# Moving the layer norm, the softplus, z, the sums and the residual additions to other slots of a hand-written schedule

## The edit

Only constants change. NORM to AFFINE go six slots later. OUT_ADD goes two slots later (the first from slot 15 to 17, which is the next tile), and the OUT_MM and IN_MM that wait for one of these additions are pushed behind it. The softplus from SP_EXP to SP_DELTA and DU go one slot later; SP_ABS stays. Z_MM goes from states 2, 3, 6, 9 to 4, 5, 7, 9. Y_COPY and the sums go one slot earlier.

```
-NORM, MEAN, CENTER = (0, 1, 2, 3), (3, 4, 5, 6), 8
-SQUARE, VARIANCE = (9, 11), (11, 12, 13, 15)
-RSTD, NEWTON, SCALE, AFFINE = 17, 19, 20, 21
+NORM, MEAN, CENTER = (6, 7, 8, 9), (9, 10, 11, 12), 14
+SQUARE, VARIANCE = (15, 17), (17, 18, 19, 21)
+RSTD, NEWTON, SCALE, AFFINE = 23, 25, 26, 27
 OUT_FIRST = (112, 112, 115, 115, 118, 121, 124)
-OUT_MM = ((None,) * 7 + (13,), (16, 16, 18, 19, 19, 21, 22, 24), (27, 28, 31, 31, 32, 34, 35, 37),
-          (41, 42, 44, 45, 47, 48, 50, 51))
-OUT_ADD = (15, 26, 39, 53)
-IN_MM = ((35, 38, 38, 39), (48, 50, 51, 51), (54, 55, 57, 58), (60, 61, 63, 64), (66, 67, 69, 70), (73, 74, 76, 77),
+OUT_MM = ((None,) * 7 + (13,), (18, 18, 19, 19, 21, 21, 22, 24), (29, 30, 31, 31, 32, 34, 35, 37),
+          (42, 43, 44, 45, 47, 48, 50, 51))
+OUT_ADD = (17, 28, 41, 55)
+IN_MM = ((35, 38, 38, 39), (48, 50, 51, 51), (56, 57, 58, 59), (60, 61, 63, 64), (67, 68, 69, 70), (73, 74, 76, 77),
...
-DT_MM, SP_ABS, SP_EXP, SP_ROUND, SP_LN, SP_REST, SP_SUM, SP_DELTA = 15, 1, 1, 3, 5, 4, 6, 7
-DU, DU_TURN, DU_T, DU_COPY = 8, DU_AFTER - 1, DU_AFTER, 15
-Z_MM, Z_TANH, Z_SILU = (2, 3, 6, 9), 12, 14
-Y_COPY, Y_BACK, Y_SKIP, Y_GATE = 4, Y_AFTER - 1, Y_AFTER + 1, 10
-SUMS = {4 + max(ns, 1): (ns,) if ns > 1 else (0, 1) for ns in range(STATE)}
+DT_MM, SP_ABS, SP_EXP, SP_ROUND, SP_LN, SP_REST, SP_SUM, SP_DELTA = 15, 1, 2, 4, 6, 5, 7, 8
+DU, DU_TURN, DU_T, DU_COPY = 9, DU_AFTER - 1, DU_AFTER, 15
+Z_MM, Z_TANH, Z_SILU = (4, 5, 7, 9), 12, 14
+Y_COPY, Y_BACK, Y_SKIP, Y_GATE = 3, Y_AFTER - 1, Y_AFTER + 1, 10
+SUMS = {3 + max(ns, 1): (ns,) if ns > 1 else (0, 1) for ns in range(STATE)}
```

## What the kernel has to compute

```
x  = x + mamba(groupnorm(x))
xn = layernorm over channels * ln_w + ln_b
xin, z = split(xn @ in_proj.T)                 # 1024 and 1024 inner channels
xs = silu(causal depthwise conv, 4 taps(xin))
dt, B, C = split(xs @ x_proj.T)                # 32, 16, 16
delta = softplus(dt @ dt_proj.T + dt_b)
h_t = exp(delta * A) * h_(t-1) + delta * xs * B_t      # 16 states per inner channel
y  = sum over the states of h * C + xs * D
out = (y * silu(z)) @ out_proj.T
```

## The kernel as it stood

| what | value |
|---|---|
| time, median of 3 runs | 5152.26 us (5151.56 to 5165.15) |
| the profiled execution's own time | 5151.01 us |
| its span, first to last instruction | 5149.3 us |
| busy share of the span: PE, DVE, ACT, POOL | 88%, 75%, 66%, 70% |
| granted TensorE clock, mean of the profiled run | 0.969 |
| first scan to the end of the 16 chunks | about 206 to 4,390 us |

### One profiled run, no edit

The page is one execution under the profiler, slowest core; times in us unless marked ns, Lnnn a source line. Parts: engine busy times, 40 slices in busy tenths (PEclk is TensorE's granted clock), DMA queues, the critical chain, the costliest instruction groups (busy, mean ns, idle before and its releaser), DMA issues. The chain is left out here.

```text
span 5149.3 us, 73875 instructions
## 1 busy us (share of the span) xinstructions
PE 4506.6 (88%) x25304; PEld 3299.9 (64%) x25304; DVE 3851.6 (75%) x4157; ACT 3403.2 (66%) x5699; POOL 3582.7 (70%) x3035
## 2 busy tenths in 40 slices
PE   1588989898989898989898989898989898898998
PEld 0366666666666666666666666666666676686786
DVE  3498888888888888888889898888888987212212
ACT  1477777767777777676767777777776775563653
POOL 1288777878787878787878787778787797432322
PEclk9799999999999999999999999999999999999999
DMA  5202020202020202020201111020202020312313
GB/s 214 74 1 83 9 83 9 83 9 81 11 79 13 79 13 79 13 79 13 70 22 55 37 43 50 24 68 19 73 6 84 4 87 9 127 58 98 106 58 114
DMA packets 276891, 288.26 MB, mean 56 GB/s; under 512 B 87376, under 2 KB 166864, under 8 KB 274992
## 3 DMA queue, kind: packets, MB, share of 16 engines
q1 hardware_dynamic: 268080, 266.91, 16.4%
q10 hardware_dynamic: 8448, 16.78, 0.9%
HBM read 246.38 MB, written 37.26 MB: 55 GB/s over the span
## 5 line engine op out<-in xcount | busy, mean ns | idle before, releaser
L743 POOL TENSOR_TENSOR hs<-hs,c_rows 128x512 f32<-128x512 f32 x2048 | 2386.6, 1184 | 577.2 <-DVE hs L690 563.6
L690 DVE TENSOR_TENSOR_SCAN hs<-da,carry,bank 128x512 f32<-128x512 f32 x1152 | 1465.9, 1272 | 254.3 <-issue 130.4
L779 PE MATMUL bank<-b_diag,du_t 128*128 128x128 f32 x9216 | 1260.6, 282 | 373.4 <-DVE hs L690 352.4
L779 PEld LDWEIGHTS bank<-b_diag,du_t 128*128 128x128 f32 x9216 | 1129.4, 194 | 474.7 <-DVE hs L690 348.8
L879 PEld LDWEIGHTS bank<-identity,hs 128*128 128x128 f32 x8192 | 1000.7, 143 | 587.2 <-issue 521.6
L479 ACT ACTIVATE da<-delta,neg_a 128x512 f32<-128x512 f32 x1152 | 824.2, 715 | 590.6 <-DVE hs L690 590.3
L879 PE MATMUL bank<-identity,hs 128*128 128x128 f32 x8192 | 1184.8, 275 | 2.2 <-POOL hs L743 2.2
L690 DVE TENSOR_TENSOR_SCAN hs<-bank,carry,hs 128x512 f32<-128x512 f32 x896 | 1115.6, 1266 | 56.8 <-ACT bank L479 54.0
L479 ACT ACTIVATE bank<-delta,neg_a 128x512 f32<-128x512 f32 x896 | 610.3, 684 | 131.6 <-DVE xs L647 90.0
L842 PE MATMUL bank<-xn,w_in 128*128 128x512 f32 x1024 | 558.3, 628 | 51.3 <-ACT delta L559 51.3
L1049 POOL TENSOR_TENSOR xg_low<-xg,xg_high 128x512 fp32r<-128x512 f32 x192 | 248.2, 1293 | 475.7 <-ACT xg_high L1073 468.1
(11 more groups left out here) (160 smaller groups left out, 5937.8 us busy)
## 6 DMA issues: line engine op xcount, KB each, us to landing
c_rows<-b_and_c_rows SPq DMA_DIRECT2D x256, 256.0 KB, 7.4
xl<-x SPq DMA_DIRECT2D x48, 1024.0 KB, 5.6
b_diag<-b_diagonals SPq DMA_DIRECT2D x144, 256.0 KB, 7.6
b_rows<-b_and_c_rows SPq DMA_DIRECT2D x112, 256.0 KB, 7.1
c_rows<-in_x SPq DMA_DIRECT2D x8, 2048.0 KB, 8.3
xn<-in_x ACTq DMA_DIRECT2D x16, 1024.0 KB, 10.1
xres<-in_x SPq DMA_DIRECT2D x64, 256.0 KB, 3.6
x<-xres SPq DMA_DIRECT2D x64, 256.0 KB, 2.0
```

What stands on the lines that cost most here:

```text
L690: dve.tensor_tensor_scan(state(n), decay, inflow, carry[:, STATE * j + n:STATE * j + n + 1], ALU.mult, ALU.add).then_inc(h_ready, 1)
L743: pool.tensor_tensor(weighted(n), state(n), c_rows[:, n, :], ALU.mult).then_inc(hc_ready, 1)
L779: mm = pe.matmul(x_ps[ring_bank(nn)][:, q * P:(q + 1) * P], du_t[:, jn % 2, q * P:(q + 1) * P], b_diag[:, w, q, :], start=True, stop=True)
```

## On the chip

Change in run time: -1.8%.

| what | before | after |
|---|---|---|
| time, median | 5156.6 us (4 runs, 5151.56 to 5165.15) | 5061.61 us (4 runs, 5061.21 to 5063.64) |
| the profiled execution's own time, its span | 5151.01, 5149.3 | 5063.64, 5061.9 |
| busy share of the span: PE, DVE, ACT, POOL | 88%, 75%, 66%, 70% | 88%, 76%, 67%, 71% |
| granted TensorE clock, mean | 0.969 | 0.979 |

The ratio is 0.982 (95% interval 0.981 to 0.983): 95 us faster, 1.8%. The two profiled executions differ by 87.4 us in span, because that of before was one of its kernel's shorter runs.

The account below looks back on a forecast made before the run. No engine saturated: DVE's waits for late inputs bound most tiles, PE tile 2. Terms -1.0 + 1.1 + 0.6 + 2.6 + 2.1 + 0.3 = 5.7 us a chunk, 86 over fifteen, off 5152.26: 5067 us; range 4960 to 5160, forecast's own 5015 to 5120.

Parts of the forecast that it names:

- Tiles 0 to 2: Norm and first two additions: 11 us of waits go, 11.5 come; tile 2, bound by PE, loses 0.5; together -1.0 a chunk.
- Tile 3: Addition moved to slot 55 shortens the 4.48 us wait of slot 53 by 1.9; later IN_MM returns 0.8: +1.1 a chunk.
- Tile 4: DVE is the bound there, so only the wait for the decay goes: +0.6 us a chunk.
- Tile 5: State 6's scan loses its 2.29 us wait and an earlier Y_COPY gives 0.4 more: +2.6 a chunk.
- Tile 6: Waits of 1.53 (scan), 0.9 (sum) and 1.5 (L637) go; a late DU_TURN costs scan 108 1.0: +2.1 a chunk.
- Tile 7: 1.26 us and the decay wait go, but POOL, DU_TURN and scans 122 and 124 return most: +0.3 a chunk.
- The signs asked for: State 6's scans unwaited in tiles 5 to 7, L605 waiting once 4 to 5 us, L764 at most 5 a chunk.
- Rival 1: DU, late on POOL, holds PE and costs each of eight tiles 1.2 us more: slower, 5210 us; chance 0.13.
- Rival 2: NEWTON's wait in the norm is 5.7 us longer than the walked 8.4, so no gain: 5152 us; chance 0.11.
- Rival 3: Each of four table changes ahead of NEWTON idles ACT another 1.28 us: no change, 5144 us; chance 0.02.
- Rival 4: New waits partly counted twice, so 11 us a chunk goes: faster, 4987 us; chance 0.17.
- Rival 5: The moves do nothing because another wait set each place: 5152 us; chance 0.02.

Follow-up runs that it names:

- z_alone: Kernel before with only z's products moved, from states 2, 3, 6, 9 to 4, 5, 7, 9: 5051.19 us, ratio 0.980.
- norm_sp_back: Kernel after with the norm, the softplus and DU back in their old slots; z, sums and additions stay moved: 5007.83 us, ratio 0.972.
- undo_norm: Kernel after with NORM to AFFINE back in their old slots, all else as changed: 5007.42 us, ratio 0.972.
- undo_adds: Kernel after with OUT_ADD, OUT_MM and IN_MM back in their old places: 5108.73 us, ratio 0.991.
- undo_softplus: Kernel after with the softplus and DU back one slot: 5053.81 us, ratio 0.981.
- undo_sums: Kernel after with Y_COPY and the sums back one slot later, as in before: 5120.9 us, ratio 0.994.
- du_8: Kernel after with only DU back in state 8, the rest of the softplus staying moved: 5055.02 us, ratio 0.981.
- rstd_22: Kernel after with RSTD in slot 22 instead of 23, ahead of the softplus' pair of table changes: 5011.87 us, ratio 0.972.
- undo_z: Kernel after with z's products back in states 2, 3, 6, 9: 5204.4 us, ratio 1.010.

## Review

### Why the prediction was right, and where its steps were not

Forecast 5067 us, measured 5061.61. Per chunk the sum was 5.7 and came to 5.9; by the profiled executions 86 us were forecast and 87.4 measured. The walk's mechanism holds where it can be followed row by row, but that the two sums lie 0.2 apart is in part luck. Taken in this order, z alone takes off 6.5 a chunk (z_alone), the sums and the additions 3.0 more (norm_sp_back), the softplus with DU 0.3 (undo_norm), and the norm puts 3.9 back. The forecast walked by tiles and had none of these sizes; errors of both signs cancel in it.

**Tiles 0 to 2, forecast -1.0, measured -0.8.** The walk along ACT's queue holds almost instruction by instruction. In the fourth chunk scan 17 has ended and scan 18 starts at 1006.62. DVE's waits after it, from its timeline:

```profile
1011.39 1.28 DVE L690 TENSOR_TENSOR_SCAN hs<-da,carry,bank 128x512 f32<-128x512 f32 x1 [1.76 <-ACT da L479]
...
1014.49 1.28 DVE L690 TENSOR_TENSOR_SCAN hs<-da,carry,bank 128x512 f32<-128x512 f32 x1 [0.64 <-ACT da L479]
...
1017.12 1.28 DVE L690 TENSOR_TENSOR_SCAN hs<-da,carry,bank 128x512 f32<-128x512 f32 x1 [0.69 <-PE bank L779]
...
1024.24 0.70 DVE L605 SCALAR_TENSOR_TENSOR bank<-bank,sq 128x512 f32<-128x512 f32 x1 [4.66 <-ACT sq L511]
```

7.75 against a forecast of 8.4, "some at scan 20, most at slot 25". And ACT's:

```profile
1008.96 0.63 ACT L505 ACTIVATE raw<-xn 128x512 f32<-128x512 f32 x1 [3.44 <-issue]
...
1016.21 1.28 ACT L574 ACT_TABLE_LOAD   x1
1017.50 0.72 ACT L574 ACTIVATE sp_e<-sp_e,units 128x512 f32<-128x512 f32 x1
1018.24 1.28 ACT L479 ACT_TABLE_LOAD   x1
...
1020.28 1.28 ACT L509 ACT_TABLE_LOAD   x1
...
1023.57 0.63 ACT L511 ACTIVATE sq<-sq 128x512 f32<-128x512 f32 x1
```

SQUARE's last quarter comes 2.3 after scan 17 (forecast 2.4), the small activations take 7.3 (7.6), the two Ln-and-Exp pairs 8.0 (8.0), and NEWTON starts 17.6 after the scan (18.0). Tiles 0 and 1 together lose 0.5, as forecast; tile 2 loses 0.2 (0.5). The addition of slot 41 does stand behind L647, but that is not what the 0.2 is: undo_norm, with the addition there too, has 31.93, as before, and undo_adds, with it back, 33.12.

But the net of 0.5 hid what is in it. The forecast set 11 us of waits that go against 11.5 that come, as though all belonged to the norm. undo_norm, with all but the norm moved, is 3.4 shorter than before in tiles 0 and 1, and NEWTON hardly waits there. So the other moves gain 3.4 there and the norm's 3.9 takes it all back. The step "L641's 3.0 and L605's 1.8 go" named cures without asking which edit makes each: the second goes without the norm's move (7.9 us in undo_norm, 26.4 in before).

**Tile 3, +1.1, measured +1.7: right direction, wrong edit first.** The step put the gain to the later addition, with the two z of slots 50 and 51 as a condition. z_alone makes the whole 1.75 with the additions where they were, and undo_adds keeps it. The addition was late because z stood ahead of the out-projection on PE: its wait goes from 4.48 to 2.76 with z's move, and the later slot only turns these 2.76 into scan 54's wait.

**Tile 4, +0.6, measured +0.2.** "Only the decay wait goes": it does, L690's second form waits for 1.2 us in all where it waited for 56.8. The runs with the softplus put back have the tile at 31.16 to 31.18 again, so it was worth 0.2 at most (undo_adds, with the softplus moved, has 31.18 too). The 56 us were a wait at face value, and a wait that only moves the next one.

**Tile 5, +2.6, measured +2.5.** z alone gives 1.5 there, not the 2.29 of its wait, since 0.54 stays and the scan of slot 92 waits 1.47 where it waited 0.98; the sums and the rest give 1.0.

**Tile 6, +2.1, measured +2.0, by a partly wrong list.** z alone gives 1.5, as its 1.53 said. L637's 1.5 goes by z too and is no gain beside it; with the sums and the additions moved half of it is back (11.3 us in all in undo_softplus), and there the softplus without DU gives 0.6 (27.22 to 26.60). The sums give 0.5 (undo_sums), and DU's lateness takes 0.8 (du_8), forecast 1.0. The forecast also had PE wait about 0.65 at DU_TURN; the timeline of PE, which answers to the earlier trace rows, has 0.60:

```profile
1193.86 0.66 PE L764 MATMUL bank<-identity,du 128*128 128x128 f32 x4 [0.60 <-POOL du L722]
```

**Tile 7, +0.3, measured +0.3.** z alone gives it.

Two sums of the recorded walk are loose. 1.72 less a sum of at most 0.60 is 1.1 to 1.7, not 1.3 to 1.7, and tile 6's three terms add to 3.9 where it counts 3.

The signs asked for are there. L605 has its one wait of 4 to 5 us, PE waits at L764 for DU 1.4 us a chunk where up to 5 were allowed, and the scans of state 6 in tiles 5 to 7, which answer to the earlier trace rows, stand in DVE's timeline without a wait.

```profile
1151.64 1.26 DVE L690 TENSOR_TENSOR_SCAN hs<-da,carry,bank 128x512 f32<-128x512 f32 x1
...
1183.43 1.25 DVE L690 TENSOR_TENSOR_SCAN hs<-da,carry,bank 128x512 f32<-128x512 f32 x1
...
1210.25 1.26 DVE L690 TENSOR_TENSOR_SCAN hs<-da,carry,bank 128x512 f32<-128x512 f32 x1
```

**Rival 1** (DU the stopper) falls: in a chunk with a front PE waits for DU in two tiles only, under 1 us each, and du_8 shows that these waits are worth 7 us in all. **Rival 2** (the norm eats it) is wrong in its size, since NEWTON's wait came out below the forecast, but right in its place: without the norm's move the same change gives 54 us more, and with NEWTON's input ahead of the softplus' pair 50 (rstd_22). **Rival 3** (table changes cost twice) falls by its own sign. In ACT's timeline above the load of 1016.21 ends at 1017.49 and the activation starts at 1017.50; the next load, at 1018.24, starts 0.02 after that activation. The Trainium skill (ScalarE: Activation LUTs, What ACT_TABLE_LOAD costs) has a drain of about 1.38 us beside each load; it is not in this trace, and the measurement decides. **Rival 4** (much more goes) didn't come for this change, but the waits are there: undo_norm gains 9.8 a chunk over before, near the rival's 11. What kept the change from it is the norm's move, and most of that is RSTD's place on ACT: rstd_22, with the norm moved, gains 9.5. **Rival 5** falls.

Two things were missed in the expectations of the experiments rather than in the forecast: z's old place is worth 8.7 in the kernel after, not the sum of four small waits, because of the knot in tile 1; and the sums and the additions are each worth more when undone than when added (3.5 + 2.7 undone, while moving both on top of z and nothing else gains 255.64 - 252.62 = 3.0). By these numbers z, the sums and the additions each take off waits that another would otherwise hold.

Five single edits beat both kernels; the fastest are undo_norm and rstd_22, at 5007 and 5012 us. A norm moved by fewer slots, so that it keeps what tile 0 gains, and DU at 8 with the norm put back were not tried.

### What to carry to other kernels

In a schedule of in-order queues, price a move by what is listed behind it on the same engine and by what will be late next; here a wait of DVE was seldom worth its length, and two thirds of what went came back elsewhere. Where several steps move at once, walk each by itself too: a net of zero over a stretch can hide a part that loses what the others win, and here one constant (RSTD a slot earlier, ahead of the other pair of table changes) was worth 50 us. When two steps that change tables fall next to each other on ACT, try first the one whose result another engine is waiting for; one run shows it here.

### What the runs showed that was not expected

A wait of PE can cost more than its length: after waits of 1.86 and 2.02 us in undo_z the granted clock was 0.60 and then 0.50, and the products that followed took up to twice as long (3.62 for four, 1.88 otherwise). The mean clock of that run was 0.959, that of after 0.979. It is not the length of the one wait that decides. In after PE waits as long at the same place, and the clock stays at 1.00; its row on PE, then the stretch:

```profile
1006.76 1.16 PE L779 MATMUL bank<-b_diag,du_t 128*128 128x128 f32 x8 [1.87 <-DVE hs L690]
```

```profile
1006.50:1010.00 3.50, 3.24 (x14) 2.05 (x15) 3.13 (x4) 1.04 (x2) 3.05 (x3) 1.00 0.26 81
```

What sets the two apart stays open. The forecast had seen such a stretch and given it no price.

The kernel after is steadier than before. Its times spread over 2.4 us, those of before over 13.6; its tile 0 takes 29.8 to 29.9 us in 14 of 15 chunks, where that of before goes from 33.5 to 36.6. What makes before vary was not looked into.
